# One fused attention and expert kernel: first expert tile fixed early and multiplied at the end of attention, weighing one unit later

## The chip, the cores and the metric

One core of a Trainium2 chip. The metric is the device time of one execution in microseconds; three runs of the kernel before gave a median of 511.39.

## What is computed

A gated cross-attention layer and a layer of experts that each get a part of the rows (x is 16 x 128 x 256, the context 16 x 128 x 192, all in fp32):

```python
h = layernorm(x)
q = layer_norm(h, g_norm) @ Wq                # 16 heads of 64
k, v = split(ctx_768 @ Wkv)
k, v = concat(null_k, k), concat(null_v, v)   # one null row ahead
attn = softmax(mask(q @ k.T / 8))
x = x + tanh(g_xattn) * layer_norm(attn @ v @ Wout, g_out)
t = layernorm(x)                              # 2048 rows
p = softmax(t @ Wr); e = argmax(p)            # 8 experts
y = gelu(t @ W1[e] + b1[e]) @ W2[e] + b2[e]   # F = 1024
x = x + tanh(g_ffn) * max(p) * y
```

## The kernel before

The kernel has no tiling framework: each engine's program is written out in order, with semaphores.

**Attention.** The 16 batches go in four groups g of four, each group's 16 heads in eight pairs hp; a unit n = 8g + hp is one pair of heads for one group, 32 in all. Projections and output products multiply operands split into a high and a low fp32r part. TensorE's loop over units does in this order: `score(n)` (masks L766, scores L773), `add_out(n-2)` (weighted output by Wout, L795, needs both parts of oT), `turn_probs(n-1)` (L813, into ps_b and ps_c), `project_q(n+1)` (L728), `project_k(n+1)` (L714), `weigh(n-1)` (L826, into ps_c), one product of values (`project_v`, L738, into ps_b) and a side task: turns of context and x for the next group, null scores, turns of h2, router logits and router counts. `v_units` says which value product belongs to which unit, `LAST_SIDE` which side task in the last group.

VectorE per unit: `maxima` (L1623 to L1635), `after_maxima`, `take_probs` of the unit before (L1661), `denominator` of the first half (L1641, L1646), `after_first_denominator`, `take_k` (L1277), `after_keys`, `denominator` of the second half, `null_probs`, `oT_low` (L1666), the side task. The three `after_` functions hold what is spread over units: null weights and low parts of weights in units 0 to 2, and the router of the group before in parts: 0 statistics, 1 and 2 the new x, 3 statistics, 4 h2 and what is listed with a row, 6 the expert of each row, 7 its place (L1405 to L1422; it waits for ScalarE's router exponential). ScalarE does exponentials (L1116) and copies out of PSUM; GpSimd normalises the weights (`normalise`, L620), does some low parts (L590) in unit 2, and lists the finished rows by expert in DRAM with indirect DMAs (`list_rows`, L613).

**Experts.** Rows of one expert are multiplied in tiles of 128 with that expert's weights, 20 tiles in this run; tile (i, j) uses buffers j of four, and j % 2 for its PSUM. Five tiles are fixed from the rows of three groups (`early_experts`, `early_rows`), the others by `late_tables`, when all rows are listed. A tile is `hidden` (L999), a turn of the next tile's rows (L920) and `outputs` (L1009) on TensorE; eight gelus on ScalarE (L1208); on VectorE `norm_rows` (L1590), `take_rows` (L1603), `take_b1` (L1616, reads the expert's number into a register) and `finish` (L1700, L1703). SyncE's queue loads, in order, weights of 2 MB (L467, L473), bias rows (L476) and the tile's rows (L488); the weights lie where attention's split weights lay: tile (0,0)'s on the value weights. Ahead of the loop over tiles the order is written out by hand for each engine, with the last group's router between the first tiles.

## Time and profile before

| what | us |
|---|---|
| median of three runs (509.7 to 513.33) | 511.39 |
| the profiled execution, its own time | 510.8 |
| its span, first to last instruction | 509.0 |
| TensorE busy (92%) | 466.8 |
| VectorE busy (61%) | 311.1 |
| ScalarE, GpSimd busy | 229.2, 143.7 |

Mean granted clock of TensorE 0.98. Times in rows are microseconds from the span's start. "PE" is TensorE, "DVE" VectorE, "ACT" ScalarE, "POOL" GpSimd, "SPq" SyncE's DMA queue. In brackets stands the engine's idle time before a row and what ended it.

### The profile page before, as it was taken

To read this page: it belongs to the slowest core of one execution; us is meant where nothing else is said; L and a number is where in the kernel's file an instruction comes from. 1 tells how busy PE (TensorE), PEld (TensorE's weight loads), DVE (VectorE), ACT (ScalarE), POOL (GpSimd) and SP (SyncE) were. 2 spreads that over 40 slices of the span, in tenths; PEclk is the share of its full clock that TensorE was granted. 3 is DMA by queue.
4 is the path that set the end of the run, shared out by engine and by line. 5 is a ranking of instruction groups with operands and counts; after the bars stand their busy time and mean duration, and the time that the engine had idled before them with its cause. 6 is when DMAs were issued, how large, how long until landed. Compare 5 with 4: busy or idle time off the path is not lost.

```text
span 509.0 us, 10590 instructions
## 1 busy us (share of the span) xinstructions
PE 466.8 (92%) x3649; PEld 400.2 (79%) x3649; DVE 311.1 (61%) x900; ACT 229.2 (45%) x858; POOL 143.7 (28%) x156
## 2 busy tenths in 40 slices
PE   5897999999999999999999799668897999999995
PEld 5576778878878878878877687557796999999994
DVE  4699886556887676887676976856663222222221
ACT  3355655455565555565554455323341322333231
POOL 3434631132523126523125223140223010111111
PEclk9799999999999999999999999979999999999998
DMA  8921886686100001000001000079927999999970
GB/s 245 291 73 66 254 260 218 198 290 197 34 2 1 1 1 44 1 2 1 2 0 44 1 1 3 2 232 338 376 69 247 381 374 368 340 330 316 331 265 19
DMA packets 62468, 79.13 MB, mean 155 GB/s; under 512 B 6154, under 2 KB 54733, under 8 KB 62416
## 3 DMA queue, kind: packets, MB, share of 16 engines
q1 hardware_dynamic: 60592, 74.19, 44.5%
q0 software_dynamic: 1728, 4.23, 2.2%
q8 instruction: 29, 0.48, 0.4%
q14 instruction: 23, 0.19, 0.1%
q10 hardware_dynamic: 96, 0.04, 0.0%
HBM read 55.99 MB, written 22.99 MB: 155 GB/s over the span
## 4 chain that ended last, share of the span: by engine, by line
PE 73%; DVE 20%; issue 4%; ACT 2%; POOL 1%; DVEq 0%; POOLq 0%
PE ps_acc L795 8%; PE ps_c L1009 7%; PE ps_a L728 7%; PE ps_acc L999 6%; PE ps_s L999 6%; PE ps_b L1009 6%; PE ps_b L738 6%; PE ps_c L826 5%; PE ps_d L714 4%; PE ps_s L773 4%; DVE rowmax L1623 2%; PE ps_b L813 2%; PE ps_c L813 2%; PE ps_s L766 2%; DVE probsT L1661 2%
## 5 line engine op out<-in xcount | busy, mean ns | idle before, releaser
L620 POOL TENSOR_TENSOR probs<-probs,recip 128x512 f32<-128x512 f32 x64 | 69.0, 1079 | 196.3 <-DVE recip L1646 196.3
L1116 ACT ACTIVATE probs<-ps_s,nmax 128x128 f32<-128x128 f32 x256 | 90.3, 365 | 74.3 <-DVE nmax L1632 74.3
L795 PE MATMUL ps_acc<-wout_split,oT 128*128 128x256 f32 x384 | 56.7, 300 | 9.8 <-DVE oT L1666 9.8
L795 PEld LDWEIGHTS ps_acc<-wout_split,oT 128*128 128x128 f32 x384 | 49.9, 198 | 14.3 <-DVE oT L1666 11.5
L1623 DVE TENSOR_REDUCE rowmax<-ps_s 128x4 f32<-128x512 f32 x64 | 44.0, 688 | 23.6 <-PE ps_s L773 21.5
L650 POOL DMA_INDIRECT out_dram<-y_sb,xs_sb x20 | 19.9, 994 | 125.3 <-DVE y_sb L1703 125.3
L728 PE MATMUL ps_a<-x_split,wq_split 128*128 128x512 f32 x192 | 53.4, 414 | 1.1 <-DVE x_split L1271 1.1
L1116 ACT ACTIVATION_READ_ACCUMULATOR probs<-ps_s,nmax 128x1 f32 x256 | 52.3, 204 | 0.0
L1208 ACT ACTIVATE hT<-ps_acc,b_cur 128x128 f32<-128x128 f32 x80 | 22.8, 368 | 51.6 <-PE ps_acc L999 42.5
L714 PE MATMUL ps_d<-ctx_split,wk_split 128*128 128x512 f32 x160 | 42.0, 393 | 2.2 <-DVE wk_split L1302 2.2
L826 PEld LDWEIGHTS ps_c<-probsT,v_sb 128*64 128x64 f32 x512 | 28.1, 139 | 19.4 <-DVE probsT L1661 10.1
L826 PE MATMUL ps_c<-probsT,v_sb 128*64 128x128 f32 x512 | 35.9, 283 | 7.9 <-DVE probsT L1661 7.9
L1208 ACT ACTIVATE hT<-ps_s,b_cur 128x128 f32<-128x128 f32 x80 | 22.6, 371 | 41.3 <-PE ps_s L999 36.6
L738 PE MATMUL ps_b<-wv_split,ctx_split 128*128 128x512 f32 x140 | 40.0, 416 | 1.2 <-DVE wv_split L1302 1.1
L728 PEld LDWEIGHTS ps_a<-x_split,wq_split 128*128 128x128 f32 x192 | 34.5, 193 | 7.3 <-issue 1.7
L999 PEld LDWEIGHTS ps_s<-xsT,w_sb 128*128 128x128 f32 x320 | 37.1, 192 | 2.4 <-issue 2.0
L999 PE MATMUL ps_s<-xsT,w_sb 128*128 128x128 f32 x320 | 37.5, 276 | 1.3 <-issue 1.3
L999 PEld LDWEIGHTS ps_acc<-xsT,w_sb 128*128 128x128 f32 x320 | 37.2, 192 | 1.7 <-issue 1.3
L999 PE MATMUL ps_acc<-xsT,w_sb 128*128 128x128 f32 x320 | 37.5, 276 | 0.7 <-DVE xsT L1603 0.6
L714 PEld LDWEIGHTS ps_d<-ctx_split,wk_split 128*128 128x128 f32 x160 | 30.0, 188 | 8.9 <-DVE wk_split L1302 2.4
L1009 PE MATMUL ps_b<-w_sb,hT 128*128 128x256 f32 x160 | 36.2, 380 | 0.0
L1009 PE MATMUL ps_c<-w_sb,hT 128*128 128x256 f32 x160 | 36.2, 380 | 0.0
(225 smaller groups left out, 773.7 us busy)
## 6 DMA issues: line engine op xcount, KB each, us to landing
w_sb<-in_L_ffn_W_dram SPq DMA_DIRECT2D x40, 1024.0 KB, 8.5
rows_list<-filling SPq DMA_DIRECT2D x8, 2210.0 KB, 8.5
xs_sb<-rows_list SPq DMA_DIRECT2D x21, 130.0 KB, 4.8
b_sb<-in_L_ffn_b_dram SPq DMA_DIRECT2D x20, 128.0 KB, 9.3
x_sb<-in_x_dram SPq DMA_DIRECT2D x4, 512.0 KB, 6.8
ctx_sb<-in_ctx_dram SPq DMA_DIRECT2D x4, 384.0 KB, 4.0
wq_raw<-in_L_xattn_Wq_dram SPq DMA_DIRECT2D x2, 512.0 KB, 6.4
wout_raw<-in_L_xattn_Wout_dram SPq DMA_DIRECT2D x1, 1024.0 KB, 10.9
```

Of the source, the lines that this page charges most:

```text
L620: pool.tensor_tensor(part, part, over(recip[:, half, :], 2, P), ALU.mult).then_inc(probs_ready, 1)
L714: ins = pe.matmul(ps_d[:, :], wk_split[:, w, hp * P:(hp + 1) * P], ctx_split[:, g % 2, c, :], start=(i == 0), stop=(i == 4))
L728: ins = pe.matmul(ps_a[:, :], wq_split[:, w, k, hp * P:(hp + 1) * P], x_split[:, g % 2, t, k, :], start=(i == 0 and k == 0), stop=(i == 2 ...
L738: ins = pe.matmul(v_bank(unit), ctx_split[:, g % 2, c, b * P:(b + 1) * P], wv_split[:, w, half * GP:(half + 1) * GP], start=(i == 0), stop ...
L773: ins = pe.matmul(ps_s[:, h * GP + b * P:h * GP + (b + 1) * P], qT[p, cols], kT[p, cols], start=False, stop=True, skip_group_check=True)
L795: ins = pe.matmul(ps_acc[:, b * D:(b + 1) * D], oT[:, o, b * P:(b + 1) * P], wout_split[:, w, hp, :], start=(hp == 0 and b % 2 == 0 and i ...
L826: ins = pe.matmul(ps_c[h * DH:(h + 1) * DH, b * P:(b + 1) * P], v_sb[:, half, b, at + h * DH:at + (h + 1) * DH], probsT[:, h * GT + b, :], ...
L999: ins = pe.matmul(ps_h[par][:, f * P:(f + 1) * P], w1_sb[j][:, c, f * P:(f + 1) * P], xsT[par][:, c, :], start=(c == 0), stop=(c == KD - 1))
L1009: ins = pe.matmul(ps_y[par], hT[par][:, f, :], w2_sb[j][:, f, :], start=(f == 0), stop=(f == FC - 1))
L1116: ins = act.activation(probs[n % 2][:, half * GT + b, :], ps_s[:, half * GP + b * P:half * GP + (b + 1) * P], ACT.Exp, bias=nmax[:, half, ...
L1208: act.activation(hT[par][:, f, :], ps_h[par][:, f * P:(f + 1) * P], ACT.Gelu, bias=b1_cur[par][:, f:f + 1]).then_inc(h_sb[par], 1)
L1623: dve.tensor_reduce(rowmax[:, half, :], ps_s[:, half * 512:(half + 1) * 512].rearrange("p (j n) -> p j n", n=P), AX_X, ALU.max).then_inc(r ...
```

## The change

A `first_tile` on VectorE picks, from the rows of two groups, an expert that has a full tile, so tile (0,0) is loaded as soon as the last value product is done, its hidden product stands in unit 31 (in ps_a and ps_d, its turned rows in ps_d), and its output product, in two halves, among the last output products of attention. Weighing moves one unit later, ahead of keys and queries; the output product moves behind the turns; unit 31's turns go to ps_s; value products move by a unit, and wait for the turned weights. Router parts move to after the first denominator. Running places start at each expert's region (`runs`, `upto`), which leaves out three instructions of part 7; the tables get shorter and come in two steps (`early_experts` after unit 31's null weights, `late_experts` and `late_rows`), each with its own count of the semaphore. `low_wout` follows the keys of unit 1. ScalarE's router exponential of the last group stands after tile (0,3). The diff, cut to its core, without eight columns of indentation:

```diff
-LAST_SIDE = (None, None, None, TURN_H2, LOGITS, COUNTS, None, None)
+LAST_SIDE = (None, None, None, None, TURN_H2, LOGITS, COUNTS, None)
...
-    if n < 4:
-        return ([(0, 0, b) for b in range(GT)], [(0, 1, 0), (0, 1, 1)], [(0, 1, 2)], [(0, 1, 3)])[n]
-    if hp < 4:
-        return [(g, 1, hp)]
-    return [(g + 1, 0, hp - 4)] if g + 1 < NG else []
+    if n < 2:
+        return ([(0, 0, 0), (0, 0, 1)], [(0, 0, 2), (0, 0, 3), (0, 1, 0)])[n]
+    if n <= GT:
+        return [(0, 1, n - 1)]
+    if hp == 0:
+        return [(g, 0, GT - 1)]
+    if hp <= GT:
+        return [(g, 1, hp - 1)]
+    return [(g + 1, 0, hp - GT - 1)] if g + 1 < NG else []
 V_UNITS = [u for n in range(UNITS) for u in v_units(n)]
-V_BY_DVE = ((0, 0, 1), (0, 0, 3), (0, 1, 1))
-V_BANKS = {(0, 0, 1): ps_c, (0, 0, 2): first_banks[2], (0, 0, 3): first_banks[3], (0, 1, 1): first_banks[2]}
+V_BY_DVE = ((0, 0, 1), (0, 0, 3))
+V_BANKS = {(0, 0, 1): ps_c, (0, 0, 3): first_banks[2], (0, 1, 0): first_banks[3]}
...
+    sp.wait_ge(first_ready, 1)
+    sp.wait_ge(proj_v, len(V_UNITS))
+    weights(0, 0, reused=False)
+    sp.wait_ge(listed, 16 * GT * (NG - 2))
+    rows(0, 0, reused=False)
     sp.wait_ge(early_ready, 1)
-    sp.wait_ge(proj_v, len(V_UNITS))
     sp.wait_ge(proj_k, UNITS)
-    for j in range(NB):
+    e = expert_of(0, 1)
+    first_weights(e, 0, 1, reused=False)
+    sp.wait_ge(early_ready, 2)
+    sp.wait_ge(listed, 16 * GT * (NG - 1))
+    rows(0, 1, reused=False)
+    second_weights(e, 0, 1, reused=False)
+    for j in range(2, NB):
         weights(0, j, reused=False)
-        if j == 0:
-            sp.wait_ge(early_ready, 2)
-            sp.wait_ge(listed, 16 * GT * (NG - 1))
         rows(0, j, reused=False)
...
+    sp.wait_ge(tables_ready, 2)
...
-        if last and hp == 6:
-            list_rows(NG - 2)
...
+    list_rows(NG - 2)
...
         if n < Q_NULLS:
             q_nulls(n)
         if n >= 2:
+            weigh(n - 2)
+        if n + 1 < UNITS:
+            project_k(n + 1)
+            pe.wait_ge(q_ready, n + 1)
+            project_q(n + 1)
+        if n >= 1:
+            turn_probs(n - 1)
+        if n >= 2:
             add_out(n - 2)
         if n >= 2 and (n - 1) % HP == 0:
             add_null(n // HP - 1)
-        if n >= 1:
-            turn_probs(n - 1)
-        if n + 1 < UNITS:
-            pe.wait_ge(q_ready, n + 1)
-            project_q(n + 1)
-            project_k(n + 1)
-        if n >= 1:
-            weigh(n - 1)
+        if n + 1 == UNITS:
+            hidden(0, 0)
         tall_side(n)
+        if n >= 1 and v_units(n):
+            pe.wait_ge(pT_ready, 2 * n - 1)
         if n == 0:
             pe.wait_ge(wv_low, 2)
             pe.wait_ge(cols_ready, 1)
-        if n == 1:
-            pe.wait_ge(wv_low, 4)
         for i, unit in enumerate(v_units(n)):
+            if n == 1 and i == 2:
+                pe.wait_ge(wv_low, 4)
             if n == 1 and i == 1:
...
+        if n == UNITS - 2:
+            pe.wait_ge(k_ready, UNITS)
+            turn_rows(0, 0)
...
+    weigh(UNITS - 2)
+    turn_probs(UNITS - 1)
     add_out(UNITS - 2)
-    turn_probs(UNITS - 1)
     weigh(UNITS - 1)
     turn_null(NG - 1)
-    turn_rows(0, 0)
+    outputs(0, 0, 0, FC // 2)
     add_out(UNITS - 1)
     add_null(NG - 1)
...
+    outputs(0, 0, FC // 2, FC)
+    turn_next(0, 0)
     pe.wait_ge(acc_free, NG)
     hidden(0, 1)
     turn_next(0, 1)
     outputs(0, 1)
+    hidden(0, 2)
+    turn_next(0, 2)
+    outputs(0, 2, 0, FC // 2)
     pe.wait_ge(h2_ready, NG)
     turn_h2(ps_a, 0).then_inc(side_ps, 1)
     turn_h2(ps_d, 1).then_inc(h2_turned, 1)
+    outputs(0, 2, FC // 2, FC)
     pe.wait_ge(side_free, LATE_TASKS + 1)
     pe.wait_ge(h2_second, NG)
     router_logits().then_inc(tall_ps, 1)
+    hidden(0, 3, 0, 2)
     turn_tall(ps_a, talls_before(UNITS) + 1).then_inc(side_ps, 1)
-    hidden(0, 2)
+    hidden(0, 3, 2, FC)
+    turn_next(0, 3)
     pe.wait_ge(side_free, LATE_TASKS + 2)
     pe.wait_ge(onehot_ready, NG)
     router_counts().then_inc(side_ps, 1)
-    turn_next(0, 2)
-    outputs(0, 2)
-    tile(0, 3)
+    outputs(0, 3)
     hidden(1, 0)
...
+        if n >= 2:
+            oT_high(n - 2)
...
+    oT_high(UNITS - 2)
     tile(0, 0)
+    oT_high(UNITS - 1)
+    take_null(NG - 1)
     tile(0, 1)
+    tile(0, 2)
     act.wait_ge(side_ps, LATE_TASKS + 1)
     take_h2(0, ps_a).then_inc(side_free, 1)
     act.wait_ge(h2_turned, NG)
     take_h2(1, ps_d).then_inc(h2_second, 1)
     take_tall(ps_a, talls_before(UNITS) + 1)
+    tile(0, 3)
     router_exp(NG)
-    tile(0, 2)
-    tile(0, 3)
     tile(1, 0)
...
+        link(dve.tensor_copy(runs[:, :, 0], region[:, :]))
+        link(dve.tensor_scalar(last_region[:, :], region[:, :], float(-FILL), None, ALU.add))
+        link(dve.tensor_scalar(iota_rows[:, :], iota_s[:, :], float(P), None, ALU.mult))
...
             flat = "p e t -> p (e t)"
-            by_expert = ranks[:, 1, :].rearrange("p (e t) -> p e t", e=E)
             step(dve.tensor_tensor_scan(upto[:, :, :].rearrange(flat), keep_scan[:, :, :].rearrange(flat),
-                                        ranks[:, 1, :], 0.0, ALU.mult, ALU.add))
-            step(dve.tensor_tensor(base[:, :, :], upto[:, :, :], by_expert, ALU.subtract))
-            step(dve.tensor_tensor(base[:, :, :], base[:, :, :], over(taken[:, :], 2, GT), ALU.add))
-            step(dve.tensor_tensor(base[:, :, :], base[:, :, :], over(region[:, :], 2, GT), ALU.add))
-            step(dve.tensor_tensor(r_a[:, :, :], ranks[:, 0, :].rearrange("p (t e) -> p t e", e=E),
-                                   base[:, :, :].rearrange("p e t -> p t e"), ALU.add))
+                                        runs[:, :, :].rearrange(flat), 0.0, ALU.mult, ALU.add))
+            step(dve.tensor_tensor(r_a[:, :, :], ranks[:, :, :], upto[:, :, 0:GT].rearrange("p e t -> p t e"),
+                                   ALU.add))
             step(dve.tensor_tensor(r_a[:, :, :], r_a[:, :, :], onehot[:, :, :], ALU.mult))
             step(dve.tensor_reduce(pos_f[:, :], r_a[:, :, :], AX_X, ALU.add))
-            step(dve.tensor_copy(pos_i[:, :], pos_f[:, :]))
-            step(dve.tensor_tensor(taken[:, :], taken[:, :], upto[:, :, GT - 1], ALU.add))
-            dve.sem_inc(placed, 1)
-    def table_parts(n0, n):
-        return iota_s[:, 0:n], has[:, n0:n0 + n, :], t_a[:, 0:n, :]
-    def expert_table(tiles, n0, n):
-        tile, is_of, part = table_parts(n0, n)
-        by_tile = over(tile, 2, E)
-        link(dve.tensor_tensor_scan(ends[:, :], ones_e[:, :], tiles, 0.0, ALU.mult, ALU.add))
-        link(dve.tensor_tensor(starts[:, :], ends[:, :], tiles, ALU.subtract))
-        link(dve.tensor_tensor(is_of, over(ends[:, :], 1, n), by_tile, ALU.is_gt))
+            dve.tensor_copy(pos_i[:, :], pos_f[:, :]).then_inc(placed, 1)
+            step(dve.tensor_copy(runs[:, :, 0], next_row))
...
+    def first_tile():
+        link(dve.tensor_tensor(fill_f[:, :], next_row, region[:, :], ALU.subtract))
+        link(dve.scalar_tensor_tensor(out=fill_f[:, :], in0=fill_f[:, :], scalar=float(P), in1=iota_e8[:, :],
+                                      op0=ALU.is_ge, op1=ALU.mult))
+        link(dve.tensor_reduce(first_full[:, :], fill_f[:, :], AX_X, ALU.min))
+        link(dve.tensor_scalar(eid_i[:, 0:1], first_full[:, :], float(E), None, ALU.add))
+        link(dve.tensor_scalar(row_i[:, 0:1], first_full[:, :], float(E), float(CAP), ALU.add, ALU.mult))
+        link(dve.tensor_scalar(has[:, 0, :], iota_e8[:, :], first_full[:, 0:1], None, ALU.is_equal))
+        dve.sem_inc(first_ready, 1)
...
     def after_maxima(n):
-        g, hp = divmod(n, HP)
         if n == 0:
             low_kv(wv_raw, wv_split, 0, wv_high, wv_low)
         if n == 4:
             later_constants()
+    def after_first_denominator(n):
+        g, hp = divmod(n, HP)
+        if n == 0:
+            null_weights()
+        if n == 1:
+            low_kv(wv_raw, wv_split, 1, wv_high, wv_low)
         if hp == 0 and g > 1:
             router(g - 2, 7)
         if 0 < g < NG - 1:
+            if hp == 3:
+                router(g - 1, 1)
+            if hp == 4:
+                router(g - 1, 2)
             if hp == 5:
                 router(g - 1, 4)
             if hp == 7:
                 router(g - 1, 6)
         if g == NG - 1:
             if hp == 2:
-                router(g - 1, 0)
+                router(g - 1, 1)
             if hp == 3:
-                router(g - 1, 3)
-            if hp == 5:
+                router(g - 1, 2)
+            if hp == 4:
+                router(g - 1, 4)
+            if hp == 6:
                 router(g - 1, 6)
-            if hp == 6:
+            if hp == 7:
                 router(g - 1, 7)
-    def after_first_denominator(n):
-        g, hp = divmod(n, HP)
-        if n == 0:
-            null_weights()
-        if n == 1:
-            low_kv(wv_raw, wv_split, 1, wv_high, wv_low)
-            low_wout()
-        if 0 < g < NG - 1 and hp == 3:
-            router(g - 1, 1)
-        if g == NG - 1:
-            if hp == 2:
-                router(g - 1, 1)
     def after_keys(n):
         g, hp = divmod(n, HP)
+        if n == 1:
+            low_wout()
         if 1 <= n < NG:
             stats_x(n)
         if n == 2:
@@ -1541,17 +1596,19 @@
         if 0 < g < NG - 1:
             if hp == 2:
                 router(g - 1, 0)
-            if hp == 3:
-                router(g - 1, 2)
             if hp == 4:
                 router(g - 1, 3)
         if g == NG - 1:
-            if hp == 2:
-                router(g - 1, 2)
+            if hp == 1:
+                router(g - 1, 0)
             if hp == 3:
-                router(g - 1, 4)
+                router(g - 1, 3)
+            if hp == 4:
+                first_tile()
+            if hp == 5:
+                take_b1(0, 0)
             if hp == 6:
-                early_experts()
+                norm_rows(0, 0)
...
         maxima(n)
         after_maxima(n)
-        if n >= 1:
-            take_probs(n - 1)
+        if n >= 2:
+            oT_low(n - 2)
         denominator(n, 0)
         after_first_denominator(n)
         if n + 1 < UNITS:
             take_k(n + 1)
+        if n >= 1:
+            take_probs(n - 1)
         after_keys(n)
         denominator(n, 1)
         null_probs(n)
-        if n >= 1:
-            oT_low(n - 1)
+        if n == UNITS - 1:
+            early_experts()
         for unit in v_units(n):
             if unit in V_BY_DVE:
                 take_v(unit)
@@ -1687,8 +1746,10 @@
             dve.wait_ge(null_ps, 1)
             take_null_scores(0, ps_d)
         if n == UNITS - 2:
-            early_rows()
+            take_rows(0, 0)
+    oT_low(UNITS - 2)
     take_probs(UNITS - 1)
+    early_rows()
     oT_low(UNITS - 1)
...
-    norm_rows(0, 0)
-    take_rows(0, 0)
-    take_b1(0, 0)
     take_b1(0, 1)
+    norm_next(0, 0)
     take_attention(NG - 1)
+    take_next(0, 0)
     router(NG - 1, 0)
-    norm_next(0, 0)
+    finish(0, 0)
     router(NG - 1, 1)
     router(NG - 1, 2)
-    take_next(0, 0)
+    norm_next(0, 1)
     router(NG - 1, 3)
-    finish(0, 0)
     take_b1(0, 2)
-    norm_next(0, 1)
+    take_next(0, 1)
     router(NG - 1, 4)
-    take_next(0, 1)
+    taken_early()
     finish(0, 1)
+    norm_next(0, 2)
     take_b1(0, 3)
-    norm_next(0, 2)
+    take_next(0, 2)
     take_logits(LATE_TASKS + 1)
     router(NG - 1, 6)
-    take_next(0, 2)
+    finish(0, 2)
+    norm_next(0, 3)
     take_counts(LATE_TASKS + 2)
     router(NG - 1, 7)
-    finish(0, 2)
+    late_experts()
+    late_rows()
     take_b1(1, 0)
-    norm_next(0, 3)
-    late_tables()
     take_next(0, 3)
     finish(0, 3)
     finish(1, 0)
```

## Rows read from the trace of the kernel before

**Rows 1.** The page: TensorE's share of the span, its instructions.
```profile
PE 466.8 (92%) x3649; PEld 400.2 (79%) x3649; DVE 311.1 (61%) x900; ACT 229.2 (45%) x858; POOL 143.7 (28%) x156
```

**Rows 2.** Windows by stage, TensorE alone: stretch, length, busy, granted clock, DMA share, GB/s.
```profile
20.84:76.67 55.83, 49.69 (x421) 0.99 0.56 170
...
115.14:192.13 76.99, 75.00 (x646) 1.00 0.12 38
...
268.69:326.21 57.52, 52.58 (x441) 0.97 0.03 11
326.21:357.48 31.27, 21.89 (x165) 0.89 0.75 246
357.48:384.31 26.83, 24.19 (x177) 1.00 0.58 205
```

**Rows 3.** Chain that ended last, one steady unit: start us, us, what.
```profile
107.28 1.61 PE ps_acc L795 x12
...
109.77 1.38 PE ps_a L728 x6
111.15 1.14 PE ps_d L714 x5
112.28 1.02 PE ps_c L826 x16
113.31 1.36 PE ps_b L738 x5
...
115.21 0.32 PE ps_s L766 x2
...
116.42 0.67 PE ps_acc L795 x4
```

**Rows 4.** Timeline of VectorE, the maxima of one unit: start us, us, instruction.
```profile
107.31 0.69 DVE L1623 TENSOR_REDUCE rowmax<-ps_s 128x4 f32<-128x512 f32 x1 [1.24 <-PE ps_s L773]
...
109.04 0.17 DVE L1635 TENSOR_TENSOR null_diff<-nmax,nsn 128x8 f32<-128x8 f32 x1
```

**Rows 5.** Timeline of VectorE, router part 1 in group 1 and behind attention.
```profile
139.61 2.43 DVE L1368 SCALAR_TENSOR_TENSOR att_cur<-att_cur,mv_a,gout_row 128x256 f32<-128x256 f32 x4
...
353.39 1.67 DVE L1368 SCALAR_TENSOR_TENSOR att_cur<-att_cur,mv_a,gout_row 128x256 f32<-128x256 f32 x4
```

**Rows 6.** Timelines of VectorE and GpSimd in start-up.
```profile
31.21 0.69 DVE L1277 COPY kT<-ps_d 128x512 f32<-128x512 f32 x1
...
58.00 2.56 POOL L590 TENSOR_TENSOR wk_split<-wk_raw,wk_split 128x512 fp32r<-128x512 f32 x2
```

**Rows 7.** Timeline of TensorE in unit 31 and behind it.
```profile
330.13 1.70 PE L795 MATMUL ps_acc<-wout_split,oT 128*128 128x256 f32 x12 [2.64 <-DVE oT L1666]
...
335.50 1.98 PE L826 MATMUL ps_c<-probsT,v_sb 128*64 128x128 f32 x16 [2.79 <-DVE probsT L1661]
```

**Rows 8.** Timelines of GpSimd and of SyncE's queue: last listing, first rows.
```profile
334.46 0.96 POOL L613 DMA_INDIRECT rows_list<-stage,pos_i  x1 [0.30 <-issue]
...
341.06 0.35 SPq L488 DMA_DIRECT2D xs_sb<-rows_list  x1
```

**Rows 9.** Timelines of ScalarE, then VectorE: table load, gelus, bias, part 7, late tables.
```profile
370.28 1.28 ACT L1208 ACT_TABLE_LOAD   x1 [0.74 <-PE ps_s L999]
371.57 2.17 ACT L1208 ACTIVATE hT<-ps_s,b_cur 128x128 f32<-128x128 f32 x8
...
348.30 0.17 DVE L1616 COPY b_cur<-as_cols 128x8 f32 x1 [0.62 <-issue]
...
373.00 0.19 DVE L1405 TENSOR_REDUCE r_sum<-r_b 128x4 f32<-128x32 f32 x1
...
375.54 0.17 DVE L1422 TENSOR_TENSOR taken<-taken,upto 128x8 f32<-128x8 f32 x1
...
377.62 0.17 DVE L1466 TENSOR_SCALAR tiles_i<-taken 128x8 int32<-128x8 f32 x1
...
383.42 0.15 DVE L1475 TENSOR_SCALAR used_i<-ends 128x1 int32<-128x1 f32 x1
```

172 lines of the change are left out of this document (95 added, 77 removed).

## Prediction

> **What bounds the kernel now.** I read the engine shares first: TensorE is busy 92% of the span [rows 1], so the change can only win what TensorE idles, or loses at the lower clock, and it can lose by adding either. The windows by stage then say where that is [rows 2]: from the second score to the end of the first group's start-up TensorE idles 6.1 us (55.83 less 49.69), in each of the two middle groups 2.0 us (76.99 less 75.00; the second is alike), in the last group up to the score of unit 31 4.9 us, from there to the first product of tile (0,1) 9.4 us at a mean clock of 0.89, and from there to tile (1,0) 2.6 us. After 401.33 us the tiles follow each other on TensorE; the change leaves that stage alone.
>
> The chain of waits of one steady unit gives the unit's terms [rows 3]: weighted output 1.61, two turns of the weights 0.88 (107.28 and 1.61 up to 109.77), queries 1.38, keys 1.14, weighing 1.02, values 1.36, and score with masks 1.21 (115.21 to 116.42). That is 8.6 us; with the side task and null turn (0.54, from the values' end to 115.21) 9.14, which is the distance from one output product to the next (116.42 less 107.28). So a steady unit has no slack at all on TensorE.
>
> **The new order inside a unit.** Nothing of TensorE's work goes; weighing n-1 becomes weighing n-2 ahead of keys and queries, and the output product moves behind the turns. What changes is which VectorE result is late. With the score's start as zero, the score ends at 1.2. VectorE's maxima then take from 1.5 to 3.4 (first maximum 107.31, last difference ends at 109.21) [rows 4]. Weighing ends at 2.2, ScalarE's copy of it at 2.8, the exponentials of the first half at 4.5, and the reciprocal at 4.8. Keys end at 3.4, queries at 4.75, turns at 5.6, output product at 7.25, and there the values want the first half of the turned weights out of their bank, a wait that is new. VectorE delivers it after the reciprocal, a key copy (0.6) and a half (0.6): 6.1. So VectorE may spend 1.2 us between its first denominator and the key copy for nothing, and each microsecond more is paid on TensorE. Queued behind that wait are the side task and the next score, and VectorE and ScalarE wait for that score.
>
> Exactly there the change puts router parts. Part 1 measures 2.43 us beside a GpSimd product and 1.67 alone [rows 5]; behind the reciprocal it runs beside one, so 2.4. The Trainium skill (SBUF — State Buffer, Who interferes with whom) says that a VectorE instruction with two SBUF inputs contends with a GpSimd one that reads SBUF; by it parts 2 and 4 would grow as well, to some 2.4. I take part 2 at 1.7 (the same form and size as part 1 alone), part 4 at 1.9 (an estimate, four such instructions and three small ones), part 6 at 1.1 and part 7 at 2.0: nine linked instructions where the old part needs twelve from 373.00 to 375.71, so 0.226 each [rows 9]. Stalls: 1.2 + 0.5 + 0.7 + 0 + 0.8 = 3.2 us a group against 2.0 now. That is +1.2 a group, **+2.4** for both; bounds -4.0 (all cover holds) and +5.5 (the other parts swell like part 1).
>
> **Start-up.** Unit 0 has two value products where it had four, but unit 1's score still waits for the key copy behind the null weights, which ends at 31.9 [rows 6]: TensorE is through at about 29.4 and idles 2.6 us (0.6 now). In unit 1 keys come first and wait for the null query scores (0.7), then the values wait for the turned weights (2.4); both long waits of now (3.0 together) go. Unit 2 has none. In unit 3 the keys of unit 4 are wanted right behind weighing, at 57.7, but GpSimd's low parts (2.56 us behind its normalising [rows 6]) are ready at about 60.3: 2.65 us where now 1.2 are lost. In unit 4 the later constants with three more instructions, some 2.35 us, stand ahead of the low part of the output, for which the turns wait: 1.8 us where now 1.2 are lost. Unit 5's score thus comes 2.0 us later than now, with one weighing and one value product less done; these are paid in the last group and behind unit 31, and counted there. **+2.0**, bounds -1 and +5.
>
> **Last group.** From unit 25's score the units take, by the terms above, 9.8; 10.9 (the attention copy now follows the null product at 8.3, router part 0 stands behind it, and part 1 comes next: a stall of 2.3); 9.1; 10.7 (h2 turn 0.9 and part 4's stall of 1.2); 8.3; 8.4: 57.2 against 57.52, although the sixth now holds tile (0,0)'s turn. The lower clock in the old unit 27 is in the 57.52. Where a gap or a short instruction (attention copy, finish, h2 turn) has no row, it is read from the timeline of its engine in the same stage. **-0.3**, bounds -4 and +3.
>
> **End of attention.** Now TensorE waits 2.64 us for the output's low part and 2.79 us for turned weights, and then runs at half clock, weighing in 1.98 us against 1.02 [rows 3, 7]. In the new order, with the score of unit 31 as zero: weighing 29 to 2.2, a wait for the low part to 4.0, turns and output product 29 to 6.5, hidden product of tile (0,0) to 10.1 (its weights left in unit 28, 20 us before), weighing 30 and turns 31 to 12.0, 0.4 us of waiting, output product 30 and weighing 31 to 15.1, null turn and half the outputs to 17.1, output product 31 to 18.7, null product 19.8, second half 21.5, turn 21.7, copy 22.2. ScalarE's gelus start at 11.8 with a table load (1.28), and are done at 15.3. The rows of tile (0,1) wait for the listing of group 2: GpSimd starts it behind its last normalising at 9.5 and issues to 14.4; now the rows leave 5.6 us after the last issue ends (341.06 against 335.42 [rows 8]), with 2 MB of weights in flight. With one MB in flight I take 3: rows there at about 19.5, in time. At 5.6 tile (0,1) is 2 us late. So 22.2 against 31.27: **-9.1**, bounds -10 and -6.
>
> **Tiles (0,1) to (1,0).** The attention copy of the last group now ends only 1.3 us before tile (0,1) starts; formerly it ended 6.5 us before. VectorE does part 0 (2.05), the finish of (0,0) (0.9), parts 1 and 2 (1.7 each) and then the rows of (0,2), whose turn TensorE wants 3.6 us after its start and gets at 6.75: 3.1 us idle. Then outputs (0,1), hidden (0,2), half outputs, h2 turns 0.9, half outputs, logits 0.5 and hidden (0,3) end at 23.0. Now the step that matters: ScalarE's router exponential stands behind all gelus of tile (0,3). From the end of hidden (0,3): four gelus 1.1 (half of eight in 2.17), the table load 1.28 [rows 9] and the exponential, with its wait 0.4, give 2.8; part 7, 2.0; the late tables, 16 linked instructions for 23 in 5.95 us [rows 9], 4.15; bias 0.8 [rows 9]; copy of the rows 0.4: 10.2. TensorE is through outputs (0,3) at 3.8 and waits 6.4 us for that copy. Tile (1,0) starts at 33.2 against 26.83: **+6.4**, bounds +3 and +8.
>
> The Trainium skill (ScalarE: Activation LUTs, Rules for kernel authors) advises to do all of one table set before switching, which this move does. In the trace both loads stand ahead of tile (0,2)'s gelus, beside TensorE's hidden product [rows 9]; here that is cover enough, and the later switch costs a wait.
>
> **Clock.** An idle time of 6.4 us is longer than the 2.79 behind which the clock was at 1.2 GHz [rows 7]. The stage with 0.89 lost at most 31.27 x 0.11 = 3.4 us by it [rows 2], the whole episode; weighing and output product there lost about 2.3. I take **+1.6** on tile (1,0), bounds 0 and +3.4.
>
> **Sum.** 2.0 + 2.4 - 0.3 - 9.1 + 6.4 + 1.6 = +3.0 us. The profiled execution took 510.8 us (span 509.0 and 1.8 around it), so 513.8. It lies 0.6 under the median of 511.39: 514.4 on the scale of the median. Early weights, smaller tables for the first tiles (their weights and rows have landed before they are used in both orders) and fewer constants cost and give nothing by themselves.
>
> **Rivals.** *A, the later weighing covers all (faster).* If VectorE's parts fit beside TensorE, because the waits for turned weights and low parts that the chain shows now simply go, start-up gives 0, each middle group -2.0, and the last group -3: -9.1 + 6.4 + 1.6 - 7 = -8.1, 503.3 us. For it: all middle stalls of now are of that kind. Against it: the new wait in front of the values with 1.2 us of slack, and parts of 1.7 to 2.4. 0.17. *B, the gaps let the clock fall (slower).* The idle times of start-up (2.6, 0.7, 2.4, 2.65) and of units 26 and 31 drop the clock three times more, at 1.6 each: +4.8, 519.2 us. It decides from gaps like those of 2.64 and 2.79 that stand 5 us apart now. Against it: one gap of 2.64 alone kept full clock. 0.25. *C, the listing is late as now*: +2.1, 516.5. 0.05. *D, the table switch.* If the exponential waits as long again as the load takes behind it, +1.3, 515.7; against it: gelus follow their load at once, 371.57 behind 370.28 [rows 9]. The Trainium skill (ScalarE: Activation LUTs, What ACT_TABLE_LOAD costs) puts about 2.66 us on a switch, its drain included. 0.03. The forecast keeps 0.50.
>
> **Numbers.** One per cent, about what a measurement of this kernel tells from no change, is 5.1 us: faster below 506.3, slower above 516.5. Rival A and little else is faster: 0.16. B, half of C, and the forecast's own upper tail (the bounds of the middle and last groups) are slower: 0.31. Within: 0.53. The range that leaves 2 in 10 out is 506.0 to 520.0.
>
> **What would show it.** Right: TensorE idle about 6 us ahead of tile (1,0), ended by the row copy behind the late tables; about 3 us inside tile (0,1), ended by the normalised rows; 22 us from unit 31's score to tile (0,1); gaps ahead of the value products in units with router parts; 2.6 us ahead of unit 1's score. Wrong: no wait ahead of the values, or a tile (1,0) that starts under 29 us after tile (0,1).

## The result, and the profile after

The changed kernel takes **536.32 us** (median, 534.65 to 538.93) beside 512.18 us for the kernel before on the same chip: a ratio of 1.048, 95% interval 1.042 to 1.055. The forecast was 514.4 with a range up to 520.0. The time is far outside it, on the side that the text had called the likelier of the two. The profiled execution took 537.62 us with a span of 535.9, where the one before had 509.0; the 26.9 us between the spans are what has to be found. One execution of one experiment, rows together, fell in a slower state (535.51 us) and is left out of its time and ratio below.

First the page's engine line, then the windows by stage of TensorE, cut at the same instructions as before. The rest of the first group with one unit (86.09 to 123.85) and the second middle group are not shown:

```profile
PE 474.4 (89%) x3649; PEld 408.4 (76%) x3649; DVE 313.1 (58%) x892; ACT 224.7 (42%) x859; POOL 144.1 (27%) x155
```
```profile
21.64:86.09 64.45, 55.12 (x400) 0.86 0.45 138
123.85:204.22 80.37, 74.95 (x646) 1.00 0.12 36
284.56:344.56 60.00, 52.81 (x448) 1.00 0.15 50
344.56:368.65 24.09, 20.01 (x179) 1.00 0.33 105
368.65:409.43 40.78, 26.63 (x177) 0.83 0.63 211
```

TensorE has the same number of instructions as before [rows 1]. Start-up is 8.6 us longer than the 55.83 of [rows 2], and its granted clock is 0.86 against 0.99; 5.4 us of it are longer busy time (55.12 for 49.69) and 3.2 more idle time. A middle group is 3.4 us longer, all of it idle: the busy time is 75.0 in both. The end of attention is 7.2 us shorter, as wanted. Tiles (0,1) to (1,0) take 40.78 for 26.83. With the smaller pieces (a first score 0.8 later, the units 5 to 8 shorter by 0.7, the other middle group +3.8, the last group +2.5, tiles (1,0) to (1,2) +1.7) this sums to 26.8. From the hidden product of (1,2) on, both kernels take 107.7 us.

**Inside a middle group**, the timeline of TensorE, its value products in three units of group 1, and under it VectorE and then GpSimd at one of them:

```profile
151.53 1.43 PE L764 MATMUL ps_b<-wv_split,ctx_split 128*128 128x512 f32 x5 [1.32 <-DVE probsT L1718]
...
161.99 1.43 PE L764 MATMUL ps_b<-wv_split,ctx_split 128*128 128x512 f32 x5 [0.29 <-DVE probsT L1718]
...
172.50 1.43 PE L764 MATMUL ps_b<-wv_split,ctx_split 128*128 128x512 f32 x5 [1.69 <-DVE probsT L1718]
```
```profile
188.79 0.18 DVE L1703 RECIPROCAL recip<-denom 128x4 f32<-128x4 f32 x1
188.88 0.16 DVE L1437 TENSOR_REDUCE r_max<-logits 128x4 f32<-128x32 f32 x1
189.07 1.06 DVE L1439 TENSOR_TENSOR r_a<-logits,r_max 128x32 f32<-128x32 f32 x1
190.06 0.18 DVE L1440 TENSOR_TENSOR logits<-logits,r_max 128x32 f32<-128x32 f32 x1
```
```profile
189.05 1.04 POOL L647 TENSOR_TENSOR probs<-probs,recip 128x512 f32<-128x512 f32 x1 [5.72 <-DVE recip L1703]
```

The gaps in brackets are the new wait that the forecast named, in the units with router parts 1, 2 and 4; with 0.76 (part 6) and 1.36 (part 7) further on they make 5.4 us a group. The VectorE rows show something more. The reciprocal releases GpSimd's product, and a subtraction of 32 columns that starts 0.02 us behind that product takes 1.06 us, as long as the product; the next one, on as many columns, takes 0.18. Parts 4 and 7 have lengthened instructions too (the run "parts first" below shows the first of them again, at 1.37):

```profile
168.56 2.07 DVE L1428 TENSOR_SCALAR h<-stage,mv_h,rstd_h 128x256 f32<-128x256 f32 x4
...
198.86 0.83 DVE L1449 TENSOR_SCALAR stage<-r_max,tanhs 128x4 f32<-128x4 f32 x1
```

So have parts 1 and 2 (2.42 and 2.43 us for 1.67 and 1.66): all five router parts behind the first denominator pay.

**Start-up**: TensorE at the score of unit 1 and at the keys behind it, which took 1.40 us one unit earlier.

```profile
33.22 0.48 PE L792 MATMUL ps_s<-mask_bias,head_one 64*128 64x512 bf16 x2 [2.69 <-issue]
...
37.62 2.47 PE L740 MATMUL ps_d<-ctx_split,wk_split 128*128 128x512 f32 x5 [0.42 <-DVE nsn L1686]
```

**Tile (0,1)**: TensorE's timeline, then VectorE and SyncE's queue at the same place.

```profile
368.65 3.81 PE L964 MATMUL ps_acc<-xsT,w_sb 128*128 128x128 f32 x32 [1.35 <-DVE xsT L1660]
380.19 0.69 PE L947 MATMUL ps_b<-ident,xn_s 128*128 128x128 f32 x2 [7.73 <-DVE xn_s L1647]
380.67 5.75 PE L974 MATMUL ps_c<-w_sb,hT 128*128 128x256 f32 x16
...
399.45 3.69 PE L974 MATMUL ps_c<-w_sb,hT 128*128 128x256 f32 x16
409.43 5.16 PE L964 MATMUL ps_s<-xsT,w_sb 128*128 128x128 f32 x32 [6.29 <-issue]
```
```profile
372.93 1.67 DVE L1419 SCALAR_TENSOR_TENSOR stage<-att_cur,rstd_a,x_sb 128x256 f32<-128x256 f32 x4
379.72 0.41 DVE L1647 TENSOR_SCALAR xn_s<-xs_sb 128x256 f32<-128x256 f32 x1 [5.11 <-issue]
```
```profile
364.29 0.34 SPq L508 DMA_DIRECT2D xs_sb<-rows_list  x1
364.73 0.38 SPq L493 DMA_DIRECT2D w_sb<-in_L_ffn_W_dram  x1
...
366.52 0.38 SPq L487 DMA_DIRECT2D w_sb<-in_L_ffn_W_dram  x1
367.00 0.41 SPq L493 DMA_DIRECT2D w_sb<-in_L_ffn_W_dram  x1
...
370.82 1.25 SPq L508 DMA_DIRECT2D xs_sb<-rows_list  x1
```

TensorE waits 7.73 us for the normalised rows of (0,2). VectorE, through with router part 2 at 374.6, waits 5.11 itself. What is late is the transfer: SyncE, which sat at the wait for the listing until 364.29, issues the rows of (0,1), then the second half of that tile's weights and all of (0,2)'s, each with a bias row, and the rows of (0,2) only at 370.82, 8.9 us before they are used. Behind the gap the outputs take 5.75 us for 3.69. The gap of 6.29 ahead of tile (1,0) is there as forecast, and what follows is again long, 5.16 for 3.7.

### The profile page after: what moved, and what is told of

The parts are those of the page before. It is cut to its first block, busy times and chain, and to the rows that moved or that the text cites. A ratio compares the mean times of both kernels' runs of the same rounds, so it can differ in the third digit from the quotient of the medians.

```text
span 535.9 us, 10582 instructions
## 1 busy us (share of the span) xinstructions
PE 474.4 (89%) x3649; PEld 408.4 (76%) x3649; DVE 313.1 (58%) x892; ACT 224.7 (42%) x859; POOL 144.1 (27%) x155
## 4 chain that ended last, share of the span: by engine, by line
PE 64%; DVE 17%; issue 8%; ACT 6%; POOL 2%; DMA 1%; SPq 1%; DVEq 0%; POOLq 0%
PE ps_c L974 7%; PE ps_s L964 6%; PE ps_b L974 6%; PE ps_b L764 6%; PE ps_acc L964 6%; PE ps_a L754 5%; PE ps_c L853 5%; PE ps_s L799 5%; PE ps_d L740 4%; PE ps_acc L821 4%; ACT probs L1155 4%; DVE probsT L1718 2%; PE ps_s L792 2%; PE ps_b L718 2%; DVE stats L1287 1%
## 5 line engine op out<-in xcount | busy, mean ns | idle before, releaser
L821 PE MATMUL ps_acc<-wout_split,oT 128*128 128x256 f32 x384 | 53.8, 289 | 0.4 <-DVE oT L1723 0.4
L740 PE MATMUL ps_d<-ctx_split,wk_split 128*128 128x512 f32 x160 | 47.6, 429 | 6.5 <-POOL wk_split L617 3.4
L754 PEld LDWEIGHTS ps_a<-x_split,wq_split 128*128 128x128 f32 x192 | 38.5, 201 | 10.6 <-issue 1.7
L1167 ACT ACTIVATE oT<-ps_c 128x512 fp32r<-128x512 f32 x32 | 19.1, 598 | 62.1 <-PE ps_c L853 62.0
L764 PEld LDWEIGHTS ps_b<-wv_split,ctx_split 128*128 128x128 f32 x145 | 25.1, 188 | 24.8 <-DVE probsT L1718 19.3
L1174 ACT ACTIVATE v_sb<-ps_b 128x512 f32<-128x512 f32 x29 | 17.4, 598 | 60.2 <-PE ps_b L764 60.2
L1243 ACT ACTIVATE hT<-ps_s,b_cur 128x128 f32<-128x128 f32 x72 | 20.4, 370 | 50.0 <-PE ps_s L964 45.3
L964 PE MATMUL ps_s<-xsT,w_sb 128*128 128x128 f32 x288 | 35.0, 282 | 6.3 <-issue 6.3
L964 PEld LDWEIGHTS ps_s<-xsT,w_sb 128*128 128x128 f32 x288 | 34.8, 198 | 7.1 <-issue 6.7
L964 PEld LDWEIGHTS ps_acc<-xsT,w_sb 128*128 128x128 f32 x320 | 37.1, 192 | 3.0 <-DVE att_cur L1545 1.6
L974 PE MATMUL ps_c<-w_sb,hT 128*128 128x256 f32 x160 | 38.4, 396 | 0.0
```

The costliest lines, as they stand in the source:

```text
L740: ins = pe.matmul(ps_d[:, :], wk_split[:, w, hp * P:(hp + 1) * P], ctx_split[:, g % 2, c, :], start=(i == 0), stop=(i == 4))
L754: ins = pe.matmul(ps_a[:, :], wq_split[:, w, k, hp * P:(hp + 1) * P], x_split[:, g % 2, t, k, :], start=(i == 0 and k == 0), stop=(i == 2 ...
L764: ins = pe.matmul(v_bank(unit), ctx_split[:, g % 2, c, b * P:(b + 1) * P], wv_split[:, w, half * GP:(half + 1) * GP], start=(i == 0), stop ...
L821: ins = pe.matmul(ps_acc[:, b * D:(b + 1) * D], oT[:, o, b * P:(b + 1) * P], wout_split[:, w, hp, :], start=(hp == 0 and b % 2 == 0 and i ...
L964: ins = pe.matmul(hidden_chunk(i, j, f), w1_sb[j][:, c, f * P:(f + 1) * P], xsT[par][:, c, :], start=(c == 0), stop=(c == KD - 1))
L974: ins = pe.matmul(ps_y[par], hT[par][:, f, :], w2_sb[j][:, f, :], start=(f == 0), stop=(f == FC - 1))
```

## The experiments

Twelve kernels ran, each in three rounds against the kernel before. S0, S5, S25 and S31 are the starts of those units' scores, a group runs from its unit 1 to the next group's, (0,1) and (1,2) are the starts of those tiles' hidden products; one profile each gives the stages (us). A stage also carries what the clock did in that one execution: group 2, 80.3 us in four profiles with the changed order in attention, takes 81.9 and 82.0 in two more, at a granted clock of 0.98.

| kernel | S0 to S5 | group 1, 2 | S25 to S31 | S31 to (0,1) | (0,1) to (1,2) | median | ratio to before, 95% |
|---|---|---|---|---|---|---|---|
| before | 55.8 | 77.0, 76.6 | 57.5 | 31.3 | 43.8 | 511.5 to 512.6 | |
| changed | 64.5 | 80.4, 80.3 | 60.0 | 24.1 | 59.5 | 536.3 | 1.042 to 1.055 |
| old unit order | 59.5 | 76.1, 75.6 | 55.9 | 20.7 | 59.5 | 515.8 | 1.005 to 1.011 |
| router after probs | 61.2 | 73.8, 73.4 | 54.5 | 23.5 | 60.1 | 518.1 | 1.010 to 1.016 |
| weights before rows | 64.5 | 80.3, 80.3 | 60.0 | 32.3 | 54.7 | 538.6 | 1.046 to 1.055 |
| copy before tables | 61.3 | 80.4, 81.9 | 60.0 | 24.2 | 58.9 | 534.7 | 1.043 to 1.050 |
| tail as before | 64.3 | 80.4, 80.3 | 60.0 | 26.2 | 49.7 | 529.9 | 1.028 to 1.041 |
| rows together | 63.8 | 80.4, 82.0 | 61.6 | 24.8 | 54.4 | 531.6 | 1.025 to 1.043 |
| fill unit 0 | 62.0 | 80.4, 80.3 | 60.0 | 24.3 | 62.1 | 539.1 | 1.047 to 1.060 |
| four edits | 62.4 | 73.8, 73.4 | 54.5 | 25.4 | 47.6 | 504.8 | 0.977 to 0.990 |
| three values | 60.3 | 73.8, 73.4 | 54.5 | 23.8 | 50.6 | 504.5 | 0.984 to 0.991 |
| hidden late | 62.1 | 73.8, 73.4 | 54.5 | 28.0 | 49.3 | 508.3 | 0.992 to 0.996 |
| before again | 58.3 | 77.0, 76.5 | 56.5 | 30.1 | 43.8 | 510.7 | 0.998 to 1.002 |
| parts first | 63.8 | 74.5, 74.1 | 54.2 | 23.0 | 60.9 | 517.9 | 1.004 to 1.017 |

### The unit's order

**Old unit order.** Weighing, value products, router places and the listing of the third group as before; first tile, tables and first-tile order as changed.

```
-                if n >= 2: weigh(n - 2)
+                if n >= 2: add_out(n - 2)
...
+                if n >= 1: weigh(n - 1)
```


> The changed kernel with the unit order of the kernel before (weighing, keys, output product, values, router parts, last-group sides), but with the early first tile, the new tables and the new order of the first tiles. Theory T (three separate losses: start-up 8.6, middle and last groups 10, first tiles 14 us): the score of unit 31 comes back to 326 us, a middle group to 77.0, start-up to 55.8, and the loss of the first tiles stays: tile (1,0) over 38 us behind tile (0,1); total 519 to 525. Rival R (the first tile's weights and the listing are what disturbs everything): the middle groups stay at 80.4 and the total over 532.

515.81 us. The rival falls: 20.5 us of the change's loss go with the order of the unit. Theory T holds in kind: a middle group is back at 76.1 and tile (1,0) comes 38.3 us behind (0,1). Its start-up of 55.8 came as 59.5, and its total of 519 to 525 was too high.

**Router after probs.** The new order, with the router's parts moved behind the copies of the turned probabilities.

```
                 after_first_denominator(n)
...
                 take_probs(n - 1)
+                after_probs(n)
```


> The changed kernel with the router parts behind the copies of the turned weights instead of between the first denominator and the key copy. Theory T (the new wait ahead of the values meets router parts of 2.4 us beside GpSimd's product): the waits ahead of the values go, each middle group falls from 80.4 to 75.5 (TensorE's busy time 75.0), the last group by 4; total 521 to 525. Rival R (the order of weighing, keys and queries itself leaves VectorE late): the groups stay within 1 us of 80.4, total over 533.

518.08 us, better than either theory said (T: 521 to 525). TensorE has no idle time left in a middle group (stretch, length, busy):

```profile
119.24:193.06 73.82, 73.82 (x647) 1.00 0.13 39
```

So the later weighing is no mistake: without the stalls its group is 3.2 us shorter than the old one. Of that, 2.0 are the old group's idle time; the other 1.2 lie in TensorE's busy time (73.8 for 75.0), for which no run shows the reason. What costs is VectorE's work between the first denominator and those copies.

**Parts first.** The move had changed two things at once, the place ahead of the copies and the company of GpSimd's product. The router's parts go ahead of the first denominator in place of behind it: still ahead of the copies, but GpSimd's product starts only after them.

```
+                before_denominator(n)
                 denominator(n, 0)
                 after_first_denominator(n)
```


> The changed kernel with the router's five parts moved ahead of the first denominator of their unit in place of behind it; VectorE runs the same instructions between the maxima and the key copy, but GpSimd's product, which the reciprocal releases, now starts only when the part is done. In the changed kernel each part runs beside that product and is longer than in the first router-after-probabilities run: 2.42 against 1.66, 2.43 against 1.66, 2.07 against 1.37, and of the short ones one instruction each, 1.06 against 0.19 and 0.83 against 0.23: 3.7 us a group, with 5.4 us of stalls a group. Theory T (a large share of the stalls is that lengthening): the parts take their short times, 3 to 4 us of the 5.4 go (the part also uses the 0.4 us in which VectorE waits for the exponentials), a middle group takes 75.5 to 78 in place of 80.4, and the total is 525 to 531. Rival R (the stalls come from the place in the queue alone): the parts are short but the denominators, the products and the turns behind them come later, a middle group stays at 79.5 to 81 and the total at 534 to 538.

517.9 us, and a group of 74.5: the idle time is gone, more than theory T asked (75.5 to 78, 525 to 531). VectorE in the units with parts 4 and 6, and TensorE over the group:

```profile
163.76 1.37 DVE L1428 TENSOR_SCALAR h<-stage,mv_h,rstd_h 128x256 f32<-128x256 f32 x4
...
182.77 0.19 DVE L1439 TENSOR_TENSOR r_a<-logits,r_max 128x32 f32<-128x32 f32 x1
```
```profile
122.09:196.60 74.51, 74.49 (x647) 1.00 0.13 39
```

The parts have their short times (1.67, 1.66, 1.37, and 0.19 and 0.23 for the two short instructions): 3.7 us a group. The parts also fill what VectorE waits for the exponentials ahead of those denominators in the changed kernel, three times 0.44 and twice 0.73, 2.8 a group. Together 6.5 us could be had where the stalls were 5.4. The run does not part the two: of the 5.4, the lengthening can be 3.7 at most. On which side of one reciprocal the parts stand decided 12 us in the two middle groups.

### The first tiles

**Weights before rows.** SyncE issues the weights of (0,1) and (0,2) before it waits for the listing.

```
             first_weights(e, 0, 1, reused=False)
+            second_weights(e, 0, 1, reused=False)
+            weights(0, 2, reused=False)
             sp.wait_ge(early_ready, 2)
...
             rows(0, 1, reused=False)
-            second_weights(e, 0, 1, reused=False)
...
```


> The changed kernel, SyncE's queue alone changed: both weights of tile (0,1) and the weights of (0,2) are issued before the wait for the row table and the listing, then the rows of (0,1) and (0,2). Theory T (the 7.7 us ahead of the turn of (0,2)'s rows are weights that queue behind the wait for the listing): the gap falls to about 3 us, the time of VectorE's router parts, and the outputs behind it run at full clock (3.5 instead of 5.75): 6 to 7 us off, total 529 to 531. Rival R1 (VectorE's chain is the cause): no change of the gap. Rival R2 (the listing is slowed by weights in flight, as before the change): the rows of (0,1) leave later by 3 us and the gain is under 4 us.

538.59 us, nothing gained. The wait for the rows of (0,2) goes, but tile (0,1) itself now starts 8 us later: its rows are issued at 366.47, 2.2 us later than in the changed kernel, and with the weights in flight VectorE gets them at 374.51, 8.0 us behind their issue where it was 2.1. The gap only changed its tile; theory T had not reckoned with that, rival R2 had in part.

**Rows together.** The other way round: the three row transfers first, then the weights.

```
             rows(0, 1, reused=False)
+            rows(0, 2, reused=False)
+            rows(0, 3, reused=False)
             second_weights(e, 0, 1, reused=False)
             for j in range(2, NB):
                 weights(0, j, reused=False)
-                rows(0, j, reused=False)
```


> The changed kernel with SyncE issuing the rows of (0,1), (0,2) and (0,3) together once all is listed, ahead of the second half of the weights of (0,1) and the weights of (0,2) and (0,3). Theory T (the 7.7 us ahead of the turns of (0,2) are the rows' wait behind weights on the queue): that wait goes to under 2 us, the clock stays up in the outputs of (0,1), and (0,1) to (1,0) goes from 40.8 to 31 to 35; some of it comes back at the late tables (6.3 us grow towards 9), so (0,1) to (1,2) falls from 59.5 to 53 to 57 and the total to 529 to 534. Rival R (whatever is freed is taken back by the chain of the last router, which ends at the late tables): (0,1) to (1,2) stays within 1.5 of 59.5.

531.58 us. The 7.73 fall to 2.66, for under 2 as T said, and (0,1) to (1,2) to 54.4, within its 53 to 57: what TensorE waited for was the rows behind the weights. (0,1) to (1,0) took 37.1, longer than its 31 to 35, since 5.2 us now stand ahead of the turns for (1,0).

**Copy before tables.** The bias and row copies of (1,0) go ahead of the last router part and the late tables.

```
             norm_next(0, 3)
+            take_b1(1, 0)
+            take_next(0, 3)
             take_counts(LATE_TASKS + 2)
...
             late_rows()
-            take_b1(1, 0)
-            take_next(0, 3)
```


> The changed kernel with bias and row copy of tile (1,0) ahead of the last part 7 and the late tables on VectorE. Theory T: the 6.3 us ahead of tile (1,0) go, but only a part is won, because the next wait, for the rows of (1,1), hangs on the same tables and on the listing: hidden product (1,1) starts 2 to 3 us earlier than in the changed kernel, at about 418; total 533 to 534.5. Rival R (the tables have slack behind them): the whole 6.3 and the cold clock behind it, 7.7 us, are won: 528.6.

534.73 us. The 6.3 us ahead of (1,0) vanish and come back one and two tiles on (14.7 for 11.4, 9.7 for 7.3); 0.6 us is left, and the total is just above T's range. The gap was the last router's chain showing, not the copy's place.

**Tail as before.** The hand-written order of the first tiles from the outputs of (0,1) on, on all three engines, as it was.

```
             outputs(0, 1)
-            hidden(0, 2)
-            turn_next(0, 2)
-            outputs(0, 2, 0, FC // 2)
             pe.wait_ge(h2_ready, NG)
...
```


> The changed kernel with the order of the first tiles from the outputs of (0,1) on as it was before: logits and counts around the hidden product of (0,2), the router's parts back in their old gaps, the table switch ahead of the gelus of (0,2), one chain for the late tables right behind the last rows' normalisation. All up to the first product of (0,1) stays (start-up, middle, last group, the first tile at the end of attention). Theory T (the stall ahead of the turns of (0,3)... (0,2) comes from the rows of (0,2) waiting behind weights, and the late tables come late because the last router's parts stand behind more tiles): the old order brings the late tables some 4 to 8 us nearer to the end of attention but leaves the wait for the rows of (0,2): (0,1) to (1,2) from 59.5 to 50 to 55, the total 526 to 532, and nothing ahead of it moves. Rival R (the tail's length is set by the row and weight transfers alone): (0,1) to (1,2) stays within 1.5 of 59.5 and the total at 535 to 538.

529.85 us, with (0,1) to (1,2) at 49.7, 9.8 us less: T, and a little beyond its 50 to 55. Its "nothing ahead of it moves" was wrong: TensorE waits 3.41 us, where it was 1.35, for the copy of the rows of (0,1), which now stands behind router part 0, and S31 to (0,1) goes from 24.1 to 26.2.

### Start-up, the early tile, and a faster version

**Fill unit 0.** Three products of 512 columns that nothing uses, in the gap ahead of unit 1's score.

```
+                if n == 0:
+                    for _ in range(3):
+                        pe.matmul(ps_acc[:, 0:512], ident[:, :], x_columns, ...)
```


> The changed kernel with three more products of 512 columns at the end of unit 0, into a bank whose sums are not begun yet and are begun anew; they compute nothing that is used. They stand where TensorE idled 2.69 us at 33 us before the clock fell. Theory T (the start-up is longer since the clock falls behind that gap): the granted clock stays at full from 33 to 40, the keys of unit 1 take 1.4 and not 2.5, and the score of unit 5 comes 1.5 to 4 us earlier (S0 to S5 61 to 63), the total 533 to 535. Rival R (the waits for the low parts and for the maxima set the start-up, and the clock only fills them): S0 to S5 within 1 of 64.5 or longer.

S0 to S5 is 62.0, inside T's range, but the total is 539.1. The clock stays at full until 40.87 and falls there, behind a wait of 2.43. The tail was 2.6 us longer: behind the same wait of 6.3 the hidden products of (1,0) and (1,1) took 6.75 and 5.46 us for 5.16 and 3.83, so the lower clock lasted longer. The run does not tell the theories apart, since the same start-up without these products took 61.2 to 64.5 in other profiles.

**Before again.** The kernel before, for the spread of its start-up.

> The kernel before, unchanged, once more, for the spread of its start-up and of the granted clock there from one execution to the next (the changed kernel's start-up took 61.2 to 64.5 in five profiles of the same order). Theory T (with no gap over 1.9 us in the start-up the clock stays up each time, so the longer start-up of the changed order belongs to its gaps): S0 to S5 55.3 to 56.3, the total within 0.5% of the other runs. Rival R (the fall of the clock in the start-up comes by chance in any order): S0 to S5 58 or more with a stretch below full clock.

The total is the same (510.66), but S0 to S5 is 58.3: rival R is right that the clock falls by chance in the old order too. TensorE's null query scores in the first profile, then in this one:

```profile
43.31 1.08 PE L747 MATMUL ps_d<-x_split,wqn_twice 128*32 128x128 f32 x32 [1.91 <-DVE kT L1277]
```
```profile
43.37 1.94 PE L747 MATMUL ps_d<-x_split,wqn_twice 128*32 128x128 f32 x32 [1.93 <-DVE kT L1277]
```

The same instruction behind the same wait, at full and at half speed; start-up is 2.5 us longer with the second, and in the run with the old unit order, where it took 1.93, 3.6 us longer (59.5).

**Four edits.** Router after probs, tail as before, rows together, and the low parts of the keys' weights ahead of a normalisation on GpSimd, the only one shown here.

```
-                normalise(n, 1)
                 if n == 2:
                     low_parts(wk_raw, wk_split, wk_high, wk_low)
+                normalise(n, 1)
...
```


> The changed kernel with four edits at once, as a version that might beat both: the router's parts behind the copies of the turned probabilities, the order of the first tiles as before, the rows of (0,1) to (0,3) issued together, and the low parts of the keys' weights ahead of the second normalisation of unit 2 on GpSimd. Theory T (the stalls are separate and the savings add): the middle and last groups as with the first edit alone (S5 at 80 to 82, S31 at 318 to 321), 20 to 24 from there to (0,1) without the listing's wait, (0,1) to (1,2) 50 to 55 and 107.7 behind it: 504 to 510 in all, faster than the kernel before (512). Rival R (the tail cannot start earlier than the lists of the third group and the late tables allow, so what attention saves is taken back): 513 to 519.

**504.8 us**, 1.65% less than the kernel before (ratio 0.977 to 0.990): the total is as T said. The stages are not quite: unit 5's score comes at 84.0 for 80 to 82 and S31 to (0,1) takes 25.4 for 20 to 24, and the tail makes up for it with 47.6 for 50 to 55. The low parts' edit itself shows no gain: the 3.4 us wait at unit 3 goes, one of 2.48 for 1.9 comes a unit later with half speed behind it, and units 3 and 4 take 24.9 us where router after probs, at full clock, took 24.2.

**Three values.** Without the low parts' edit; a third value product in unit 0, and the copy of (0,1)'s rows ahead of router part 0, as in the changed kernel (the first of the two is shown).

```
-                return ([(0, 0, 0), (0, 0, 1)], [(0, 0, 2), (0, 0, 3), (0, 1, 0)])[n]
+                return ([(0, 0, 0), (0, 0, 1), (0, 0, 2)], [(0, 0, 3), (0, 1, 0)])[n]
...
```


> The version of the run before (router's parts behind the probabilities, first tiles in the old order, rows together) without its low-parts edit, and with two more: a third value product of the first half stands in unit 0 and not in unit 1, real work in the gap of 2.7 us at 33 us (the first dummy products went there), and the copy of the rows of (0,1) goes ahead of the last router's first part. Theory T (the start-up loses to gaps at units 0 and 1 and to the clock behind them; the copy's 3.4 us wait is the router part ahead of it): the gap at 33 us falls to 1.3, S0 to S5 takes 58 to 61 (62.4 before), S31 to (0,1) 23 to 24 in place of 25.4; the total 500 to 504. Rival R (the gap only moves to the next unit, as with the dummy products, and the router's delay comes back at the late tables): S0 to S5 61 to 64 and 504 to 507.

504.54 us, a shade above T's range. S0 to S5 (60.3) and S31 to (0,1) (23.8) are as T said; (0,1) to (1,2) is 3.0 us longer, as the rival said. TensorE ahead of the turns of (0,2), in the four edits and then here:

```profile
356.43 0.44 PE L948 MATMUL ps_b<-ident,xn_s 128*128 128x128 f32 x2 [1.33 <-DVE xn_s L1647]
```
```profile
353.57 0.69 PE L948 MATMUL ps_b<-ident,xn_s 128*128 128x128 f32 x2 [4.19 <-DVE xn_s L1647]
354.05 5.78 PE L975 MATMUL ps_c<-w_sb,hT 128*128 128x256 f32 x16
```

The normalised rows stand behind the last router's parts on VectorE, and come 33.0 us behind the score of unit 31 here and 32.6 there: what the copy wins, that chain takes back, and behind the longer wait the outputs take 5.78 for 3.62. The total cannot be told from that of the four edits.

**Hidden late.** The four edits, with the early tile's hidden product beside its outputs and not in unit 31.

```
-                if n + 1 == UNITS:
-                    hidden(0, 0)
...
+            hidden(0, 0)
             outputs(0, 0, 0, FC // 2)
```


> The version of the run before, with the first expert tile's hidden product moved out of unit 31, right ahead of its outputs at the end of attention: TensorE has nothing of the tile between the last unit's pieces. Theory T (the hidden product fills the wait for the last copies and otherwise only changes places): the gap ahead of the last turns grows by the hidden product's length less what it used to wait, and the outputs then wait for the gelus: S31 to (0,1) 1 to 4 us more than 25.4, the rest the same, the total 506 to 509. Rival R (the end of attention is set by the chain of attention, router and tables, so where the hidden product stands costs nothing): within 0.7 us of 504.8.

508.28 us, 3.5 more, of which 2.6 at the end of attention and 1.7 behind it: T holds, but for its "the rest the same". The early tile is worth having there.

## Why the prediction was wrong

The mechanisms that it named were nearly all there, and of its five signs three came true (6.29 us ahead of (1,0), gaps ahead of the values, 2.69 ahead of unit 1's score); the wait inside (0,1) was 7.73 for 3, and the end of attention took 24.1 for 22. But every term of the sum erred, and all to the same side.

- **Middle groups, +2.4: measured +7.2.** The new wait, its place and its cause were right, and part 1, whose duration beside GpSimd stood in [rows 5], cost 1.32 for 1.2 forecast. The step that failed is "I take part 2 at 1.7 ... part 4 at 1.9, part 6 at 1.1 and part 7 at 2.0", all taken as without a GpSimd product beside them. All ran beside one: part 4 stalled 1.69 for 0.7, part 6 0.76 for 0, part 7 1.36 for 0.8. Part 2 was longer as well, 2.43, yet stalled 0.29 for 0.5. The upper bound of 5.5 assumed that parts swell "like part 1" and did not hold either. The rule of the Trainium skill (SBUF — State Buffer, Who interferes with whom) that the text set aside says that a VectorE instruction with two SBUF inputs contends with a GpSimd one that reads SBUF, and that the order of issue decides who blocks; the 1.06 us for 32 columns agrees, and so do the key copies from PSUM, 0.68 beside a product. But the long instructions of parts 4 and 7 have one SBUF tensor as input, with scalars for each partition, and were lengthened as well, 2.07 for 1.37 and 0.83 for 0.23; the text had counted part 4 under the rule. A sum with all parts at their length beside a product would have been nearer.
- **Rival A's premise**, that VectorE's parts fit beside TensorE, was one reordering away: with the parts behind the copies, or ahead of the denominator, the order covers all.
- **Start-up, +2.0: measured +8.6, and 0.8 ahead of it.** Most gaps were right (2.69 for 2.6, 1.81 for 1.8 in unit 4; the 2.4 ahead of unit 1's values came as 0.22 behind the slow products, and as 2.43 where fill unit 0 had kept the clock), and the one ahead of the keys of unit 4 was 3.42 for 2.65. The step that failed is that the products were priced at full clock and the fall left to rival B. In all nine profiles with this first gap of 2.7 us, the keys behind it took 2.47 us for 1.40. Some of the difference is chance: S0 to S5 takes 55.8 and 58.3 in two profiles of the old kernel and 59.5 with the old unit order, and 61.2 to 64.5 in the nine. Least against least and greatest against greatest, the order costs 5.0 to 5.4 us.
- **Last group, -0.3: measured +2.5**, by the same stalls as in the middle (1.94, 1.33 and 1.58 for parts 1, 2 and 4) and one of 1.65 ahead of the turns of (0,0)'s rows; with the parts ahead of the denominator it takes 54.2.
- **End of attention, -9.1: measured -7.2.** The mechanism was right. The rows of (0,1) left 4.7 us behind the end of the last listing (at 359.63) for 3 assumed, so rival C was partly true; and gaps of 1.56, 0.40, 0.77 and 1.35 stand where 0.4 in all was reckoned.
- **Tiles (0,1) to (1,0), +6.4: measured +13.95, and 1.7 behind it.** The 6.4 ahead of (1,0) was right (6.29). The 3.1 inside (0,1) was 7.73: the text worked out VectorE's queue to the row copy and had said of the first tiles' weights and rows that they "have landed before they are used in both orders". That sentence is the failed step. SyncE's stay at the listing's wait put the rows of (0,2) behind one and a half tiles' weights.
- **Clock, +1.6: about 3.5** in the first tiles, 2.1 on the outputs behind 7.73 and 1.4 on the hidden product behind 6.29. The forecast had one such gap. In six profiles with this wait of 6.3 the hidden product behind it took 5.2 to 6.8 us, so the changed kernel's profile has the least of them.
- **Rival B** (the clock) was real, and was priced as if it excluded the others. **Rival D** is out: the exponential starts at 401.48, behind a table load at 400.18 of 1.28. The Trainium skill (ScalarE: Activation LUTs, What ACT_TABLE_LOAD costs) puts some 2.66 us on a switch with its drain; behind this load no drain is seen.

The range was the wider error. It was built from terms whose upper bounds shared one assumption, that VectorE and the transfers come when they are due, so the ends had to be added and not weighed against each other. Even added they give +18.9 and 530.3 us, still short of 536.3: start-up, the middle groups and the tiles each went beyond their own bound.
